# An attention stage rescheduled as sixteen groups of heads, with transposes through the spare PSUM bank and constants loaded earlier

## The diff under test

The groups of heads are numbered 0 to 15 over all four batches, and every engine runs the same `group(G)` for each, unrolled. While group G is exponentiated, the last half of the maxima of group G+1 and the first half of those of group G+2 are taken; the transposes of q and k for group G+2 stand in each group and go through the bank `misc` instead of the two maxima banks. The end of a batch (output projection, statistics, normalization) is spread over the first two groups of the next batch. At the start, only three of nine loads are awaited before the projections, GpSimd splits the first four heads of batch 0 first, and only one group is transposed before the first pass begins. The 18 loads of the local layers' constants are issued in the first block, behind the first weights, and the tensors live in the outer scope.

The core of the diff (the helpers that only change the counting of waits are left out):

```diff
-        loaded, boot, k_zero, step_ok = sem("a_loaded"), sem("a_boot"), sem("a_k_zero"), sem("a_step_ok")
-        xT_mm, xT_ok, qkv_mm, qkv_ok, v_ok, split_ok, cut_ok, chain = map(
-            sem, ["a_xT_mm", "a_xT_ok", "a_qkv_mm", "a_qkv_ok", "a_v_ok", "a_split_ok", "a_cut_ok", "a_chain"])
+        rows_in, loaded = sem("a_rows_in"), sem("a_loaded")
+        boot, k_zero, step_ok = sem("a_boot"), sem("a_k_zero"), sem("a_step_ok")
+        xT_mm, xT_ok, qkv_mm, qkv_ok, v_ok, splitq_ok, splitk_ok, cut_ok, chain = map(
+            sem, ["a_xT_mm", "a_xT_ok", "a_qkv_mm", "a_qkv_ok", "a_v_ok", "a_splitq_ok", "a_splitk_ok", "a_cut_ok",
+                  "a_chain"])
...
-            sp.dma_start(ident[:], eye).then_inc(loaded, 16)
-            sp.dma_start(x1_tok[:], x.rearrange("b (t p) c -> p (b t) c", p=P)).then_inc(loaded, 16)
-            sp.dma_start(w_sb[:], wqkvT).then_inc(loaded, 16)
+            sp.dma_start(ident[:], eye).then_inc(rows_in, 16)
+            sp.dma_start(x1_tok[:], x.rearrange("b (t p) c -> p (b t) c", p=P)).then_inc(rows_in, 16)
+            sp.dma_start(w_sb[:], wqkvT).then_inc(rows_in, 16)
...
+                sp.dma_start(to, weights, allow_slow_non_contiguous=True).then_inc(arrived, 16)
+
+            for G in range(AG):
+                g = G % 4
+                upto(sp, mT_ok, G + 1)
+                for piece in range(3):
+                    sp.dma_start(qT[48 + piece:49 + piece, 4 * g:4 * g + 4, :], mT[4 * piece:4 * piece + 4, :]
+                                 ).then_inc(mrow_ok, 16)
+            sp.wait_ge(mrow_ok, AG * 3 * 16)
...
-            def first_pass(b, g, units):
-
+            def first_pass(G, units):
+
+                upto(pe, qT_ok, G + 1)
+                upto(pe, kT_ok, G + 1)
                 for unit in units:
-                    i, h, u = unit // 4, 4 * g + unit % 4, 16 * g + unit
-                    upto(pe, max_ok, b, 64, u - 1)
+                    i, h, u = unit // 4, 4 * (G % 4) + unit % 4, 16 * G + unit
+                    upto(pe, max_ok, u - 1)
                     out = max_bank[u % 2]
                     pe.matmul(out[:], qT[:, h, i * P:(i + 1) * P], kT[:, h, :], start=True, stop=True)
                     for piece in range(SLOPE_PARTS[h]):
@@ -177,16 +167,35 @@
                                          start=False, stop=True, skip_group_check=True)
                     last.then_inc(p1_mm, 1)
 
-            def turn_maxima(b, g):
-                upto(pe, m_ok, b, 4, g + 1)
-
-                if g == 0:
-                    upto(pe, sum_ok, b, 1, 0)
-                elif g == 1:
-                    upto(pe, mT_ok, b, 4, 1)
-                    upto(pe, xw_ok, b, 1, 0)
+            def turn(G, part):
+
+                tok, mm, ok = ((q_tok, turnq_mm, splitq_ok), (k_tok, turnk_mm, splitk_ok))[part]
+                upto(pe, ok, 1 if G == 0 else G // 4 + 2)
+                if part:
+                    upto(pe, qT_ok, G + 1)
                 else:
-                    upto(pe, o_ok, b, 4, g - 1)
+                    upto(pe, kT_ok, G)
+                    upto(pe, mT_ok, G - 1)
+                    if G % 4 == 3:
+                        upto(pe, sum_ok, G // 4)
+                    if G % 4 == 0:
+                        upto(pe, xw_ok, G // 4 - 1)
+                for k in range(2):
+                    p = 2 * (G % 4) + k
+                    for t in range(TPB):
+                        last = pe.matmul(misc[:].rearrange("p t n -> p (t n)").bitcast(BF16)[
+                            :, (4 * k + t) * P:(4 * k + t + 1) * P],
+                            tok[:, t, 2 * p:2 * p + 2, :].rearrange("p h n -> p (h n)"), identb[:],
+                            start=True, stop=True, is_transpose=True)
+                last.then_inc(mm, 1)
+
+            def turn_maxima(G):
+
+                upto(pe, m_ok, G + 1)
+                if G:
+                    upto(pe, o_ok, G - 1)
+                else:
+                    upto(pe, kT_ok, 2)
                 for t in range(TPB):
                     last = pe.matmul(misc[0:12, 0:2, :].bitcast(BF16).rearrange("p a n -> p (a n)")[
                         :, t * P:(t + 1) * P],
@@ -194,14 +203,13 @@
                         is_transpose=True)
...
-            def scores(b, g, j, half):
+            def scores(G, j, half):
 
                 if j == 0 and half == 0:
-                    pe.wait_ge(mrow_ok, (b * 4 + g + 1) * 48)
-                u = 8 * g + 2 * j + half
-                upto(pe, exp_ok, b, 32, u - 1)
+                    pe.wait_ge(mrow_ok, (G + 1) * 48)
+                upto(pe, exp_ok, 8 * G + 2 * j + half - 1)
...
-            def weigh(b, g, j):
-
-                upto(pe, exp_ok, b, 32, 8 * g + 2 * j + 2)
+            def weigh(G, j):
+
+                upto(pe, exp_ok, 8 * G + 2 * j + 2)
                 if j == 0:
-                    upto(pe, oT_ok, b, 4, g)
+                    upto(pe, oT_ok, G)
+                    upto(pe, v_ok, G // 4 + 1)
...
-            def turn_back(b, g):
-                upto(pe, oT_ok, b, 4, g + 1)
-                upto(pe, mT_ok, b, 4, g + 2 if g < 3 else 4)
-                if g == 3:
-                    upto(pe, o_ok, b, 4, 3)
+            def turn_back(G):
+                upto(pe, oT_ok, G + 1)
+                upto(pe, mT_ok, min(G + 2, AG))
+                upto(pe, o_ok, G)
+                upto(pe, kT_ok, min(G + 4, AG))
+                if G % 4 == 0:
+                    upto(pe, sum_ok, G // 4)
+                if G % 4 == 1:
+                    upto(pe, xw_ok, G // 4)
...
-            def turn(b, n):
-
-                if n == 0:
-                    upto(pe, split_ok, b, 2, 2)
-                    upto(pe, max_ok, b, 64, 0)
-                for tok, bank, mm, ok in ((q_tok, max_bank[0], turnq_mm, qT_ok), (k_tok, max_bank[1], turnk_mm, kT_ok)):
-                    upto(pe, ok, b, 4, n)
-                    for k in range(2):
-                        p = 2 * n + k
-                        for t in range(TPB):
-                            last = pe.matmul(bank[:].bitcast(BF16)[:, (4 * k + t) * P:(4 * k + t + 1) * P],
-                                             tok[:, t, 2 * p:2 * p + 2, :].rearrange("p h n -> p (h n)"), identb[:],
-                                             start=True, stop=True, is_transpose=True)
-                    last.then_inc(mm, 1)
-
             def turn_outputs(b):
-                upto(pe, o_ok, b, 4, 4)
+                upto(pe, o_ok, 4 * b + 4)
+                upto(pe, mT_ok, min(4 * b + 6, AG))
                 for t in range(TPB):
                     last = pe.matmul(misc[:, t, :], o_tok[:, t].rearrange("p h d -> p (h d)"), ident[:],
                                      start=True, stop=True, is_transpose=True)
                 last.then_inc(oc_mm, 1)
...
+            def group(G):
+                b, g = divmod(G, 4)
+                behind, ahead, far = b > 0, G + 1 < AG, G + 2 < AG
+                for slot in range(4):
+                    if ahead:
+                        first_pass(G + 1, range(8 + 2 * slot, 10 + 2 * slot))
+                    if slot == 0 and far:
+                        turn(G + 2, 0)
+                    scores(G, 1 + slot // 2, slot % 2)
+                    if slot == 2 and G:
+                        turn_back(G - 1)
+                    if slot % 2:
+                        weigh(G, slot // 2)
+                    if slot == 1 and far:
+                        turn(G + 2, 1)
+                if ahead:
+                    turn_maxima(G + 1)
+                scores(G, 3, 0)
+                if far:
+                    first_pass(G + 2, range(2))
+                scores(G, 3, 1)
+                weigh(G, 2)
+                if far:
+                    first_pass(G + 2, range(2, 4))
+                if g == 0 and behind:
                     turn_outputs(b - 1)
-                first_pass(b, 0, range(8, 12))
-                if behind:
+                if g == 1 and behind:
+                    turn_x1(b - 1)
+                weigh(G, 3)
+                for half in range(2):
+                    if far:
+                        first_pass(G + 2, range(4 + 2 * half, 6 + 2 * half))
+                    if ahead:
+                        scores(G + 1, 0, half)
+                if g == 0 and behind:
                     project_out(b - 1)
-                first_pass(b, 0, range(12, 16))
-                turn_maxima(b, 0)
-                first_pass(b, 1, range(4))
-                for half in range(2):
-                    scores(b, 0, 0, half)
-                if behind:
-                    upto(pe, mT_ok, b, 4, 1)
-                    turn_x1(b - 1)
-                for g in range(4):
-                    for j in range(3):
-
-                        for half in range(2):
-                            if g < 3:
-                                first_pass(b, g + 1, range(4 * j + 4 + 2 * half, 4 * j + 6 + 2 * half))
-                            scores(b, g, j + 1, half)
```

(246 more changed lines are left out.)

150 lines of the change are left out of this document (47 added, 103 removed).

## The program it belongs to

```python
# stage 1: H = 16 heads of D = 8, B, L, C = 4, 512, 128
qh, kh, vh = (proj(q, Wq), proj(q, Wk), proj(q, Wv))          # x @ W.T, per head
bias = (-slopes)[:, None, None] * abs(pos[None, :] - pos[:, None])
scores = einsum('bhld,bhsd->bhls', qh, kh) * D ** -0.5 + bias[None]
out = einsum('bhls,bhsd->bhld', softmax(scores), vh)
x = layernorm(x + out.transpose(0, 2, 1, 3).reshape(B, L, C) @ Wo.T + bo)
# stage 2
for i in range(6):
    x = attn_layer(shift_tokens(x), Wqkv[i], q_scale[i], k_scale[i], Wo[i]) + x   # rotary, windows of 32
    x = ffn_layer(shift_tokens(x), ln_g[i], ln_b[i], W1[i], b1[i], W2[i], b2[i]) + x
out = layernorm(x_after_stage_1 + x)
```

## The kernel as it stood

| | us |
|---|---|
| median of 3 runs | 2127.57 (2124.98 to 2128.31) |
| the profiled execution: time / span | 2129.41 / 2127.6 |
| busy PE (TensorE) / DVE (VectorE) | 1861.1 (87%) / 1542.8 (73%) |
| busy ACT (ScalarE) / POOL (GpSimd) | 1382.8 (65%) / 1261.5 (59%) |

### One profiled run, no edit

The page is one execution under the profiler, slowest core; times in us unless marked ns, Lnnn a source line. Parts: engine busy times, 40 slices in busy tenths (PEclk is TensorE's granted clock), DMA queues, the critical chain, the costliest instruction groups (busy, mean ns, idle before and its releaser), DMA issues. The chain is left out here.

```text
span 2127.6 us, 47771 instructions
## 1 busy us (share of the span) xinstructions
PE 1861.1 (87%) x18048; PEld 1032.7 (49%) x18048; DVE 1542.8 (73%) x2543; ACT 1382.8 (65%) x2862; POOL 1261.5 (59%) x1111
## 2 busy tenths in 40 slices
PE   3787787865799999999999999999999999999984
PEld 2333333343455555555555555555555555555541
DVE  2667666623687888878788878888878888878753
ACT  1243343432778777778777777877787877787751
POOL 3303030003787777777787777787777787777731
PEclk9698988977899999999999999999999999999996
DMA  7000000022433234233433225333343322323300
GB/s 159 1 2 1 2 1 1 1 60 49 101 77 74 66 81 89 72 75 75 83 80 78 68 67 98 71 80 71 72 85 76 85 66 69 76 66 79 83 21 20
DMA packets 142987, 131.78 MB, mean 62 GB/s; under 512 B 85160, under 2 KB 88808, under 8 KB 142440
## 3 DMA queue, kind: packets, MB, share of 16 engines
q1 hardware_dynamic: 142768, 128.83, 27.1%
HBM read 20.94 MB, written 1.05 MB: 10 GB/s over the span
## 5 line engine op out<-in xcount | busy, mean ns | idle before, releaser
L970 ACT ACTIVATE prob<-s_in,lower,rq 128x64 f32<-128x64 f32 x1536 | 537.9, 430 | 80.6 <-POOL lower L1079 78.5
L831 PE MATMUL bank_a<-x_shift,wqk_sb 128*128 128x512 f32 x768 | 374.6, 611 | 77.0 <-ACT sq L1000 57.9
L850 PE MATMUL bank_y<-zT,wvo 128*128 128x512 f32 x768 | 345.7, 593 | 0.0
L1059 POOL TENSOR_TENSOR sumk<-sq 128x512 f32<-128x512 f32 x96 | 122.5, 1276 | 278.2 <-ACT sq L1000 278.2
L831 PEld LDWEIGHTS bank_a<-x_shift,wqk_sb 128*128 128x128 f32 x768 | 140.1, 193 | 269.5 <-issue 148.2
L850 PEld LDWEIGHTS bank_y<-zT,wvo 128*128 128x128 f32 x768 | 146.1, 190 | 184.2 <-issue 184.2
L863 PEld LDWEIGHTS bank_z<-kpad,qpair 128*32 128x32 f32 x6144 | 164.6, 110 | 101.0 <-issue 98.9
L461 DVE TENSOR_REDUCE a_negmax<-a_max 128x1 f32<-128x512 f32 x256 | 164.6, 684 | 60.7 <-PE a_max L176 60.1
L863 PE MATMUL bank_z<-kpad,qpair 128*32 128x128 f32 x6144 | 187.6, 274 | 23.9 <-ACT zT L966 22.0
L377 ACT ACTIVATE a_prob<-a_sT 128x1024 f32<-128x1024 f32 x128 | 128.8, 1023 | 119.4 <-PE a_sT L208 118.2
L438 POOL TENSOR_TENSOR a_rstd<-a_mv,eps 128x4 f32<-128x4 f32 x4 | 0.8, 200 | 330.1 <-DVE a_mv L517 330.1
(11 more groups left out here) (161 smaller groups left out, 3944.7 us busy)
## 6 DMA issues: line engine op xcount, KB each, us to landing
qpair<-qfin SPq DMA_DIRECT2D x384, 128.0 KB, 2.4
kpad<-kfin SPq DMA_DIRECT2D x768, 64.0 KB, 2.0
wqk_sb<-in_wqkv SPq DMA_DIRECT2D x24, 256.0 KB, 5.6
xk_prev<-xk_own SPq DMA_DIRECT2D x24, 192.0 KB, 2.4
ffn_sb<-in_ffn SPq DMA_DIRECT2D x6, 537.5 KB, 3.9
wv_in<-in_wqkv SPq DMA_DIRECT2D x12, 256.0 KB, 4.9
wo_in<-in_wo SPq DMA_DIRECT2D x6, 512.0 KB, 6.3
xk_prev<-xk_own SPq DMA_DIRECT2D x24, 48.0 KB, 2.3
```

The lines of the kernel that those rows point to most:

```text
L831: last = pe.matmul(bank_a[:, half, :], wqk_sb[:, layer_of(u) % 2, part, half, g * P:(g + 1) * P], cols(u), start=True, stop=True)
L850: last = pe.matmul(bank_y[:].rearrange("p (t w q) -> p t w q", w=WPT, q=WIN), wvo[:, layer_of(u), GH * g + hh, :], zT[:, n % 2, :, :, hh, ...
L970: last = act.activation(prob[:, n % 2, i, :], s_in[:, n % 2, i, :], ACT.Exp, bias=lower[:, n % 2, i:i + 1], scale=rq[:, n % 2, i:i + 1])
L1059: pool.tensor_tensor(sumk[:], sq[:, 0, :], sq[:, 1, :], ALU.add).then_inc(sumk_ok, 1)
```

## On the chip

Faster: a run takes 4.0% less time than it did.

| | median us | range |
|---|---|---|
| before (4 runs) | 2127.18 | 2124.98 to 2128.31 |
| changed (4 runs) | 2041.15 | 2040.07 to 2042.99 |

The ratio is 0.9598, 95% interval 0.9581 to 0.9614: 86 us are gone. The forecast was 2052 us in a range of 2036 to 2074.

What follows compares the result with a forecast made beforehand. It took nothing as saturated over a batch, TensorE as the limit inside one. Sum: 2127.6 - 45 (hole) - 22 (start) - 8 (local layers) = 2052 us, 8 times in 10 between 2036 and 2074 us.

Steps and rivals of the forecast that it cites:

- Filling the hole is the largest gain, 45 us.: First exponential to last oT copy: removing the 25.9 us between batches cuts 355 us to 310 us, 45 us gained.
- A group takes 19.7 us, batch end included, and the last one 14.: Stretch of exponentials: 17.6 us a group becomes 19.7 with transposes, copies and some waits; 15 x 19.7 + 14 = 310 us.
- The strongest way to slower: two maxima banks and VectorE copies in between, 25 us a group.: Each group: TensorE's strict order makes it wait for VectorE, 25 us not 19.7; about 2132 us total; slower, chance 0.02.
- The first exponential comes 22 us earlier.: Kernel start: fewer awaited loads, shorter split and fewer transposes bring the first exponential near 61 us, 22 us earlier.
- a term for which no row was given: Kernel start: three loads should be in by about 12 us, where TensorE and VectorE had begun at 22 us.
- The local layers gain 8 us from early constants.: Local layers' first products: no more 10.9 us wait for the mask load; TensorE's own start leaves about 8 us.
- The rest keeps its length.: After the stretch of exponentials: tail, folding and local layers were to keep their lengths.

## Afterwards

### Why the forecast of 2052 us held, and where its terms were off

The main cause: in the kernel before, each of the three batch boundaries had 22.5 to 25.8 us in which ScalarE had nothing to exponentiate, because the next batch's maxima were only then taken. The change fills this hole. Of the 86 us, 53 lie between the first exponential and the last copy of a group's weighted values out of PSUM (the oT copy): 355.1 us before, 302.3 us after. With the maxima stopped at the batch boundary again, the changed kernel took 2078.4 us (+37) and that stretch 335.1 us, so the hole is 33 of the 53 us.

The other 20 us show in the third and fourth groups of the batches: 137.1 us together before, 116.8 us in the changed kernel with the hole put back. TensorE's wait for the rows of maxima, which a DMA writes, was 14.8 us over the stretch before, 0.3 us with the hole put back and nothing in the changed kernel, as the maxima are ready earlier; the transposes of q and k for a whole batch no longer stand in the fourth group; and the batch end is spread. This part is read from traces, and no run divides it among the three.

The spare bank is what lets the transposes be spread at no cost. With them put back through the two banks of the maxima, at their new places, the changed kernel took 2074.2 us (+33), as TensorE and VectorE then waited for each other in each group. The kernel before, which ran the transposes where no maxima were taken, had few such waits (5.2 us in the stretch, against 30.6). With both put back it took 2099.0 us (+58), the stretch 360.6 us. Writing out the loop of the kernel before, with nothing else, gave 2129.2 against 2128.8 us: nothing. Of the other 33 us, 13.5 came from waiting at the start for three loads instead of nine: with the waits joined again the time was 2054.8 us (+13.7).

Point by point:

- **"Filling the hole is the largest gain, 45 us."** It is the largest gain; the stretch gained 52.9 us, 8 more than forecast, and 33 of them go with the hole alone. The other 20 were in the forecast's total without being named, since it counted the new groups up from 17.6 us and set the sum against the measured 355 us; that part of its accuracy was luck. The second, third and fourth groups of the first batch took 17.6, 15.2 and 20.1 us, so 17.6 was fair as a mean, but the fourth held TensorE's 2.8 us wait for the rows of maxima and all transposes of the next batch. Of VectorE's 23.5 busy us in the first hole, 12.9 were maxima; the rest were mostly the batch end and the split of the maxima, which the forecast did not list.
- **The clock, on which it had no step.** 29 of the 52.9 us are idle time of TensorE (61.6 to 32.3 us). The other 23.6 us are its busy time, 293.5 us for 2097 matmuls and 269.9 us for 2119, at a granted clock of 0.90 and 0.98 of 2.4 GHz. In the first batch before, the clock fell to the lower level, 1.2 GHz, twice: behind the 2.8 us wait for the rows of maxima in the fourth group (0.54 over the next 6 us), and late in the hole, where it was 0.50 from 170 to 180 us after TensorE had been busy for 1.0 of 5 us (0.81 over the whole 25.9 us). With the hole put back the clock was 0.94, and 2120 matmuls took 286.0 us. The page "TensorE: Matmul & The Clock Gate" of the Trainium skill, section "HAM oscillation — how this bites in real kernels", describes such clock losses in a kernel whose matmuls come in bursts with longer waits for DMA between them; the trace agrees in the fourth group, with a clock of 0.54 behind a wait for DMA. The forecast had this in it only because it counted from a group at full clock.
- **"A group takes 19.7 us, batch end included, and the last one 14."** The average of the first fifteen was (302.3 - 11.1) / 15 = 19.4 us, so the total is nearly right, but its make-up was wrong. The 2.1 us that it added to each group, meant for the transposes with the batch end inside, were not spread so evenly. An inner group stayed at 17.8 us (17.6 before): 16 transposes, 1.2 us on TensorE, and 2.6 us more of VectorE's time cost 0.2 us, since they fitted into idle time of both engines and neither waited long for the other. The three groups with a batch end took 26.4, 28.1 and 21.2 us. The last group took 11.1 us, 3 us under the estimate. Together with the 0.3 us in each of the fifteen others this is 7 of the 8 us; the rest is rounding.
- **"The strongest way to slower: two maxima banks and VectorE copies in between, 25 us a group."** It did not come: an inner group took 17.8 us. The wait it names is real but smaller, and arises only where transposes and maxima share banks, which the change avoids. With the transposes put back in the maxima banks an inner group took 19.9 us, 2.1 more; before that run at most 1 us was expected.
- **"The first exponential comes 22 us earlier."** 24.4 us: 83.3 to 58.9. TensorE's first product starts 13.5 us earlier, at 8.8 us and not at about 12, a term for which no row was given, as three loads were in by 8.4 us; joining the waits again cost 13.7 us. The shorter split and the single group of transposes gave 10.9 us, forecast as 12.
- **"The local layers gain 8 us from early constants."** 7.4 us: from the block's start at 489.1 us to VectorE's first product there (pk) at 502.35 it was 13.3 us before, and from 409.35 to 415.25 it is 5.9 us after; VectorE's wait is now 3.5 us and ends with TensorE's product. This is read from the two traces; no run undid the early loads. From the last oT copy to the start of the local layers' block, a part said to keep its length, it was 50.7 us before and 48.2 us after; TensorE's waits for reloaded weights in it fell from 6.8 to 5.4 us, and no run tested why.
- **"The rest keeps its length."** From the local layers' first pk product on VectorE to the end it was 1625.3 us before and 1625.7 us after.

Sum by landmarks: 13.5 + 10.9 + 52.9 + 9.8 - 0.4 = 86.7 us; forecast 75.

### What to carry to other kernels

Where a pipeline of several stages is restarted at each outer iteration, number the inner steps across the whole run and let the earliest stage look ahead over the boundary; the price of the hole is its idle time and, behind it, a slower TensorE clock, here 17 and 16 us. Look at the last step before the boundary too: it has nothing left to look ahead to, so a late input stops the engine there. When two engines hand tiles to each other through two banks in fixed orders, keep other products out of these banks, even if the bank they move to has other users: the same work on the same engines took 19.9 us instead of 17.8 a group only because transposes and score tiles shared two banks. And at a start with many loads, wait for what the first instruction reads: that alone was 13.7 us. An experiment that undoes two parts and brings the old time back has not shown that they are all: compare the times of the single steps as well.

### What the runs showed of the hardware

GpSimd working beside VectorE stretched some VectorE operations four to six times. Four TENSOR_SCALAR operations of 128x128 took 4.4 us while GpSimd split q and k, and 1.1 us while it did not; a TENSOR_TENSOR of 128x16 took 1.07 us in place of 0.17. The maxima (TENSOR_REDUCE from PSUM) kept their 0.65 us a piece. This cost the changed kernel about 10 us: with GpSimd splitting one of sixteen heads in two batches, and the other heads left with old values, it took 2031.1 us. The page "SBUF — State Buffer" of the Trainium skill, section "Who interferes with whom", says that VectorE and GpSimd share one pair of ports, which operations with two SBUF inputs and certain SBUF-to-SBUF operations with one need, while a reduction does not; the traces agree, with 1.07 against 0.17 us for the operation with two inputs and 0.66 against 0.65 us for a maximum.
